# The last two key tiles of each attention head as one step

## What was changed

The list of steps ends at key tile `4i + 2`. That step holds the score matmuls of both tiles `4i + 2` (256 columns) and `4i + 3` (128 columns), side by side in one bank, with one signal behind the second. One VectorE instruction adds the triangle to columns 0 to 127 and 256 to 383. ScalarE waits once, takes the same pieces of columns as before, writes both parts into one probability tile and signals once; TensorE then makes the two plus one products with V. A head has `4i + 3` steps in place of `4i + 4`, in all 1152 in place of 1280, and `plan_steps`, the order of the banks and the distances in steps (`LAG`, the six probability tiles) follow the new list. No matmul, no transpose and no exponential is added or left out.

```diff
@@ -79,6 +79,11 @@
         subs.append((q - qg0, q_hi - q, kt * 128 - (q_hi - 1)))
         q = q_hi
     return qs, 512 - qs, subs
+
+
+def parts(i, kt):
+
+    return ((kt, 0), (kt + 1, 256)) if kt == 4 * i + 2 else ((kt, 0),)
 
 
 def _plan_ebias():
@@ -260,7 +265,7 @@
 
 HEADS = head_order(0) + head_order(1)
 HEAD_AT = {x: n for n, x in enumerate(HEADS)}
-STEPS = {P: [(i, h, kt) for i, h in head_order(P) for kt in range(4 * i + 4)]
+STEPS = {P: [(i, h, kt) for i, h in head_order(P) for kt in range(4 * i + 3)]
          for P in (0, 1)}
 STEP_BASE = {0: 0, 1: len(STEPS[0])}
 DIAG = []
@@ -284,7 +289,7 @@
     for _j in range(_n + LAG + 3):
         if _j >= LAG + 3:
             _i, _h, _kt = STEPS[_P][_j - LAG - 3]
-            if _kt == 4 * _i + 3:
+            if _kt == 4 * _i + 2:
                 BACK_BANK[HEAD_AT[_i, _h]] = SB[_at % 3]
                 _at += 1
         if _j < _n:
@@ -304,9 +309,10 @@
     end = last - TAIL - 2
     act, pe = [], []
     for i, h, kt in steps:
-        _, wd, subs = _subtiles(h, i, kt)
-        act.append(sum(0.15 + w / 930 for _, w, _ in subs))
-        pe.append(wd / 2400 + min(4, 4 * i + 4 - kt) * 0.0565)
+        act.append(sum(0.15 + w / 930 for k, _ in parts(i, kt)
+                       for _, w, _ in _subtiles(h, i, k)[2]))
+        pe.append(sum(_subtiles(h, i, k)[1] / 2400
+                      + min(4, 4 * i + 4 - k) * 0.0565 for k, _ in parts(i, kt)))
     left, spare = sum(act), sum(pe)
     out = {}
     begin = KEEP * NE_U if P == 0 else 5 * NE_U
@@ -866,26 +872,26 @@
 
                 def pv(P, j):
                     i, h, kt = STEPS[P][j]
-                    qs, wd, _ = _subtiles(h, i, kt)
                     g = STEP_BASE[P] + j
                     hh = HEAD_AT[i, h]
                     tw.wait_ge(sEXP, g + 1)
-                    q0 = max(0, kt - 4 * i)
-                    for qt in range(q0, 4):
-                        b = pv_bank(hh, qt // 2)
-                        if kt == 0 and qt % 2 == 0:
-                            bank(b)
-                        m = t.matmul(pb[b][:, (qt % 2) * 256:(qt % 2) * 256 + 129],
-                                     PT[:, g % NPT,
-                                        qt * 128 - qs:qt * 128 - qs + 128],
-                                     Vb[:, kt, 0:129],
-                                     start=(kt == 0 and qt % 2 == 0),
-                                     stop=(kt == 4 * i + qt),
-                                     skip_group_check=True)
+                    for key, at in parts(i, kt):
+                        qs = _subtiles(h, i, key)[0] - at
+                        for qt in range(max(0, key - 4 * i), 4):
+                            b = pv_bank(hh, qt // 2)
+                            if key == 0 and qt % 2 == 0:
+                                bank(b)
+                            m = t.matmul(
+                                pb[b][:, (qt % 2) * 256:(qt % 2) * 256 + 129],
+                                PT[:, g % NPT, qt * 128 - qs:qt * 128 - qs + 128],
+                                Vb[:, key, 0:129],
+                                start=(key == 0 and qt % 2 == 0),
+                                stop=(key == 4 * i + qt),
+                                skip_group_check=True)
                     m.then_inc(sPV, 1)
                     if kt == 4 * i + 1:
                         free[pv_bank(hh, 0)] = (sATe, 2 * hh + 1)
-                    if kt == 4 * i + 3:
+                    if kt == 4 * i + 2:
                         free[pv_bank(hh, 1)] = (sATe, 2 * hh + 2)
 
                 def back(i, h):
@@ -905,20 +911,23 @@
                         pv(P, j - LAG)
                     if LAG + 3 <= j < n + LAG + 3:
                         i, h, kt = steps[j - LAG - 3]
-                        if kt == 4 * i + 3:
+                        if kt == 4 * i + 2:
                             back(i, h)
                     if j >= n:
                         return
                     i, h, kt = steps[j]
-                    qs, wd, _ = _subtiles(h, i, kt)
                     g = STEP_BASE[P] + j
                     tw.wait_ge((sEvA, sEvD)[P], UNIT_OF[i, h + 2] + 1)
                     b = SCORE_BANK[g]
                     bank(b)
-                    t.matmul(pb[b][:, 0:wd],
-                             KT[:, kt * 128:(kt + 1) * 128],
-                             qf(i, h)[:, qs:TB],
-                             start=True, stop=True).then_inc(sST, 1)
+                    for key, at in parts(i, kt):
+                        qs, wd, _ = _subtiles(h, i, key)
+                        m = t.matmul(pb[b][:, at:at + wd],
+                                     KT[:, key * 128:(key + 1) * 128],
+                                     qf(i, h)[:, qs:TB],
+                                     start=(key == kt), stop=True,
+                                     skip_group_check=True)
+                    m.then_inc(sST, 1)
                     free[b] = (sEXP, g + 1)
 
                 def transposes(kind, i, tl, quarters=range(4)):
@@ -1408,11 +1417,20 @@
                         if kt >= 4 * i:
                             b = SCORE_BANK[g]
                             vw.wait_ge(sST, g + 1)
-                            v.tensor_tensor(pb[b][:, 0:128], pb[b][:, 0:128],
-                                            tri[:], ALU.add).then_inc(sMSK, 1)
+                            if kt == 4 * i + 2:
+                                both = pb[b][:, :].rearrange(
+                                    "p (x n) -> p x n", x=2)[:, :, 0:128]
+                                v.tensor_tensor(
+                                    both, both,
+                                    tri[:, :].rearrange("p (x n) -> p x n", x=1
+                                                        ).broadcast_to([128, 2, 128]),
+                                    ALU.add).then_inc(sMSK, 1)
+                            else:
+                                v.tensor_tensor(pb[b][:, 0:128], pb[b][:, 0:128],
+                                                tri[:], ALU.add).then_inc(sMSK, 1)
                     if LAG <= j < n + LAG:
                         i, h, kt = steps[j - LAG]
-                        if kt in (4 * i + 1, 4 * i + 3):
+                        if kt in (4 * i + 1, 4 * i + 2):
                             hh = HEAD_AT[i, h]
                             z = 0 if kt == 4 * i + 1 else 1
                             vw.wait_ge(sPV, STEP_BASE[P] + j - LAG + 1)
@@ -1717,18 +1735,19 @@
 
                 def exps(P, j):
                     i, h, kt = STEPS[P][j]
-                    qs, wd, subs = _subtiles(h, i, kt)
                     g = STEP_BASE[P] + j
                     sw.wait_ge(sST, g + 1)
                     if kt >= 4 * i:
                         sw.wait_ge(sMSK, DIAG[g])
                     if g >= NPT:
                         sw.wait_ge(sPV, g - NPT + 1)
-                    for off, w, delta in subs:
-                        col = EB_COLS[h, delta]
-                        m = s.activation(PT[:, g % NPT, off:off + w],
-                                         pb[SCORE_BANK[g]][:, off:off + w],
-                                         AF.Exp, bias=eb[:, col:col + 1], scale=SCALE)
+                    for key, at in parts(i, kt):
+                        for off, w, delta in _subtiles(h, i, key)[2]:
+                            col = EB_COLS[h, delta]
+                            lo, hi = at + off, at + off + w
+                            m = s.activation(PT[:, g % NPT, lo:hi],
+                                             pb[SCORE_BANK[g]][:, lo:hi], AF.Exp,
+                                             bias=eb[:, col:col + 1], scale=SCALE)
                     m.then_inc(sEXP, 1)
 
                 def due(P, at):
```

## What the kernel has to compute

```python
x = x + layernorm(attn(layernorm(x)))     # x: (8, 2048, 4096), one sequence per core
x = x + layernorm(ffn(layernorm(x)))      # three 4096x4096 products with weights of +1 and -1

# attn: 32 query heads of 128, one shared key head and one shared value head
qkv = h @ Wqkv                            # Wqkv: 4096 x (4096 + 2*128)
scores = einsum('bqhd,bkd->bhqk', q, k) * 128 ** -0.5
scores = where(k_pos <= q_pos, scores + slope[h] * (k_pos - q_pos), -1e30)
attn = einsum('bhqk,bkd->bqhd', softmax(scores), v) @ Wo
```

## Where the time went without the edit

| | before |
|---|---|
| time, median of 3 runs | 4945.17 us (4885.39 to 5244.27) |
| profiled execution, span of its slowest core | 4886.0 us |
| the 8 cores in it | 4864.2 to 4886.0 us |
| granted TensorE clock, die 0 and die 1 | 0.997, 0.997 |
| busy: PE, PEld, DVE, ACT, POOL | 98%, 71%, 46%, 27%, 7% |
| chain that ended last | PE 93%, DMA 3%, DVE 2%, issue 1%, ACT 1% |
| score matmuls (L918), 1280 weight loads | first at 113.5 us, last at 2022.5 us |
| masking adds (L1411) | 512 |

### One profiled run, no edit

One profiled execution on the slowest core, in us unless ns is written; L12 is line 12 of the kernel. 1 busy time (PEld: TensorE's weight loads), 2 busy tenths in 40 slices (PEclk: granted clock), 3 DMA queues, 4 the chain that ended last, 5 costly groups with the idle time before them and its releaser, 6 DMA issues.

```text
span 4886.0 us, 101527 instructions; the slowest of 8 cores (4864.2 to 4886.0 us)
## 1 busy us (share of the span) xinstructions
PE 4764.4 (98%) x37848; PEld 3451.7 (71%) x38018; DVE 2242.5 (46%) x5110; ACT 1335.7 (27%) x3297; POOL 360.8 (7%) x655
## 2 busy tenths in 40 slices
PE   6999999999999999999999999999999999999998
PEld 4555569987555666788888864888548885488853
DVE  5244443324555444343234446654466444664434
ACT  3555541112888888511100001000010000100001
POOL 1011111111110000111100000000000000000000
PEclk9999999999999999999999999999999999999999
DMA  9465558777876454899755578775677657776566
GB/s 223 84 127 113 106 124 173 158 153 162 183 165 139 95 104 89 184 178 187 125 160 152 151 213 247 220 217 152 209 249 224 212 152 227 236 238 198 152 209 220
DMA packets 412818, 843.82 MB, mean 173 GB/s; under 512 B 37043, under 2 KB 131380, under 8 KB 391604
## 3 DMA queue, kind: packets, MB, share of 16 engines
q1 hardware_dynamic: 318596, 564.11, 38.9%
q0 software_dynamic: 93744, 273.20, 28.2%
HBM read 803.60 MB, written 171.97 MB: 200 GB/s over the span
## 4 chain that ended last, share of the span: by engine, by line
PE 93%; DMA 3%; DVE 2%; issue 1%; ACT 1%; DVEq 1%; SPq 0%; ACTq 0%; POOL 0%; POOLq 0%
PE pb L1063 31%; PE pb L1007 18%; PE pb L963 18%; PE pb L1131 14%; PE pb L878 5%; PE pb L918 4%; DMA ring<-w 1%; PE pb L934 1%; PE pb L1098 1%; PE pb L897 1%; DMA xf<-x 1%; DMA big<-x 1%; PE pb L959 0%; ACT tmp L1729 0%; DMA big<-k 0%
## 5 line engine op out<-in xcount | busy, mean ns | idle before, releaser
L1063 PE MATMUL pb<-big,ring 128*128 128x256 bf16 x14336 | 1571.4, 273 | 12.4 <-ACT tmp L1829 6.9
L1063 PEld LDWEIGHTS pb<-big,ring 128*128 128x128 fp8e4 x14336 | 1402.4, 98 | 181.4 <-issue 17.4
L1729 ACT ACTIVATE tmp<-pb,eb_sb 128x64 bf16<-128x64 f32 (+4 forms) x2720 | 985.8, 440 | 434.1 <-DVE pb L1411 218.3
L963 PE MATMUL pb<-big,ring 128*128 128x512 bf16 x3904 | 1014.4, 379 | 8.2 <-issue 1.2
L1007 PE MATMUL pb<-ring,big 128*128 128x256 bf16 x8192 | 909.7, 273 | 1.9 <-DVE big L1436 1.7
L1007 PEld LDWEIGHTS pb<-ring,big 128*128 128x128 bf16 x8192 | 798.8, 98 | 96.5 <-issue 2.4
L1131 PE MATMUL pb<-ring,big 128*128 128x512 fp8e4 x3360 | 738.6, 380 | 14.0 <-DMA ring<-w 9.5
L1131 PEld LDWEIGHTS pb<-ring,big 128*128 128x128 bf16 x3360 | 326.3, 98 | 403.9 <-issue 24.0
L963 PEld LDWEIGHTS pb<-big,ring 128*128 128x128 bf16 x3904 | 376.9, 98 | 310.3 <-issue 1.6
L878 PEld LDWEIGHTS pb<-Vb,tmp 128*128 128x128 bf16 x4352 | 341.9, 98 | 270.9 <-issue 33.5
L878 PE MATMUL pb<-Vb,tmp 128*128 128x129 bf16 x4352 | 455.4, 220 | 10.9 <-ACT tmp L1729 9.4
(11 more groups left out here) (138 smaller groups left out, 2653.8 us busy)
## 6 DMA issues: line engine op xcount, KB each, us to landing
ring<-w SPq DMA_DIRECT2D x1364, 256.0 KB, 3.1
ring<-wo POOLq DMA_DIRECT2D x256, 256.0 KB, 5.9
ring<-wq POOLq DMA_DIRECT2D x248, 256.0 KB, 5.1
w<-big SPq DMA_DIRECT2D x59, 896.0 KB, 7.3
big<-k SPq DMA_DIRECT2D x96, 512.0 KB, 8.2
w<-xf SPq DMA_DIRECT2D x37, 896.0 KB, 6.3
xf<-x POOLq DMA_DIRECT2D x28, 1024.0 KB, 9.4
xf<-x SPq DMA_DIRECT2D x26, 1024.0 KB, 12.1
```

Of the source, the lines that this page charges most:

```text
L963: m = t.matmul(pb[b][:, :].rearrange("p (t n) -> p t n", t=4), w, xn_moving(i, c), start=(c == 0), stop=(c == 31))
L1063: m = t.matmul(half2(bk), piece8(n)[:, c * 128:(c + 1) * 128], op_moving(src, SLOT_OF[k], c), start=(c == 0 and k in (0, 1, 2, 6)), stop=( ...
L1729: m = s.activation(PT[:, g % NPT, off:off + w], pb[SCORE_BANK[g]][:, off:off + w], AF.Exp, bias=eb[:, col:col + 1], scale=SCALE)
```

## Forecast, written ahead of the run

The prediction took TensorE, busy for 98% of the span, to bound the kernel. From 4886 us, 0 to -5 us for the change and some 10 us for the median gave 4893 us, between 4862 and 4955 us.

## Timing with the edit

The kernel needs nearly the same time, 0.47% less.

| | before | after |
|---|---|---|
| time, median of 9 runs | 5120.4 us (4878.69 to 5549.87) | 4958.24 us (4858.77 to 5616.0) |
| ratio | | 0.9953, 95% interval 0.9937 to 0.9969 |
| profiled execution, slowest core | 4886.0 us | 4857.2 us |
| its 8 cores | 4864.2 to 4886.0 us | 4843.5 to 4857.2 us |

Both medians are lifted by executions in which the cores of a die had a lower granted clock; the ratio is of undisturbed executions, and there the change takes 0.3% to 0.6% off, about 23 us of 4880.

What follows compares the result with a forecast made beforehand.

Steps and rivals of the forecast that it cites:

- TensorE bounds the passes: Where the change acts, TensorE is busy for 98% of the span; the change takes no matmul and no column from it.
- a hand-over between dense work and a step costs nothing: On TensorE, nothing lies between dense matmuls and a step's pieces, so one hand-over less per head saves about nothing.
- VectorE saves 22 us off the path: Masking adds on VectorE, 46% busy: 256 taking 76.3 us become 128 taking 54.3 us, 22 us less, off TensorE's path.
- the size of the waits: TensorE's waits on the path: 7.8 us for exponentials and 5.7 us for VectorE's copy back; merging could take half.
- the direction: Merging could take about 7 us of TensorE's waits or add as much, the three-step pipeline being shorter by one step per head.
- The strongest way to slower: The merged step's exponentials come late behind one signal; TensorE waits 0.5 us in each of 128 heads, 64 us, giving 4950 us.
- Both terms: Hand-overs and waits together at 0 to -5 us on 4886 us, and some 10 us for the median of scattered runs.

## Afterwards

### Why the prediction was wrong

The main cause of the gain: TensorE stalled behind the narrow steps at the end of each head, because the three-step distance from a score to its product with V, and the rotation of the three banks, are counted in steps and not in time. Merging the last two steps took two stalls away. In the second pass the product of the 512-column diagonal tile now starts a median of 2.29 us after its score in place of 1.80 us, and its stalls fell from between 10 and 12 us on a core to at most 1.9. In the first pass the last, 128-column score waited for a bank that VectorE had not yet emptied, 10.0 us on a core; with 1152 steps in place of 1280 the banks fall differently and that stall is gone. All stalls in the distances between the starts of matmuls fell from 34.3 to 12.7 us in the two passes (median of the cores), and the two passes with their Wo slices got 22.7 us shorter.

With a lag of four steps in place of three, which also moves the order of the banks, the kernel before got 16.1 us faster in these passes, so most of the gain comes without merging. With the last two steps planned at one place but not merged, it took 26.2 us more.

- That TensorE bounds the passes, and that no matmul is saved, held. The gain came in TensorE's time, 0.4% to 0.5% of the span.
- That a hand-over between dense work and a step costs nothing held. Starts follow each other at the distance of a full stream, the longer lag brought 16.1 us with all hand-overs in place, and the change in stalls accounts for the change in the passes to 1 us in every run.
- That VectorE saves 22 us off the path: it saved 19.1 us (151.1 to 132.0), and they bring little. With two masking adds in the merged step the ratio to the kernel before was 0.9960, with one 0.9953, and the passes were 3.2 us longer.
- The step that failed first was the size of the waits. The forecast took 7.8 and 5.7 us, the idle time listed for TensorE, as all that there was to win. That list counts idle time only from the end of the last matmul's record, and a record outlasts the distance to the next start: 0.27 against 0.11 us for a score of 256 columns. One stall of 0.39 us was listed as 0.23, one of 0.38 as 0.22, and shorter ones not at all. The stalls in the starts were 34.3 us. The forecast read the list up to 1900 us, and the last score starts at 2022.5 us, which left out 1.6 us of waits for exponentials (9.4 in all). A busy share of 98% hid the stalls: over the cores with all matmul records, the busy time of TensorE itself fell by 9.3 us (median 4769.5 to 4760.2) with the same 38018 matmuls. The Trainium skill, "Perfetto Trace Analysis", section "Per-engine timelines", says that the profiler estimates the end of a TensorE instruction from its size and does not observe it. The trace agrees: on core 0 of the kernel before, a score of 256 columns is recorded with 272 or 273 ns in the 100 cases where the next matmul starts at once and in the 28 where it starts late.
- The second step that failed was the direction. The forecast let the merge add as much waiting as it takes away, about 7 us, because the pipeline of three steps becomes shorter by a step per head. Fewer steps with the same lag make it longer in time, 2.29 us in place of 1.80 in the second pass, as the step that makes the product is no longer the narrow one right behind.
- The strongest way to slower, late exponentials behind one signal, did not come: TensorE's listed wait for exponentials fell from 9.4 to 1.7 us.
- The forecast was 4893 us, between 4862 and 4955: 0 to 5 us of gain, and some 10 us for the median of runs that lie far apart. Both terms were too small. The gain was about 23 us, so four of the nine executions of the kernel after took 4859 to 4861 us, just under the range. The median of all nine, 4958.24 us, lies 99 us above the lowest and just above the range, a scatter that the kernel before has too, with a median of 5120.4 us.

What stays open: merging gives 22.7 us and the longer lag 16.1, and the difference was not taken apart. Some 3 us of it can be the second masking add. With the longer lag, 4.6 to 6.2 us of stall a core sat at the last narrow score of the second pass, whose bank waits for an exponential; that stall is not there after the merge. No run changed the order of the banks alone: with the 128-column steps only held back, in the old order, the stall in the first pass fell from 10.0 to 1.4 us, so more time is enough for it, but the merge changes both.

### What to carry to other kernels

When a software pipeline has its depth in steps, ask how long the shortest run of consecutive steps lasts, not the average one: a wide item followed by narrow ones is where it runs dry. Before merging or splitting steps, see which item now follows which in each buffer of the rotation, and work out the time from the wide item's issue to its use on both sides of the change. Do the same for each buffer. Read stalls of TensorE from the distances between the starts of matmuls or weight loads, against the distance in a full stream; the idle list and the busy share both miss stalls shorter than the tail of a record.

### What the runs showed of the hardware

From the end of an exponential on ScalarE to the start of the product that waited for it there were never less than 0.14 us, and 0.15 us in most of the stalled cases. A masking add of 256 columns in two separated blocks of 128 took 432 ns, close to another add of VectorE on 256 adjacent columns of PSUM (424 ns); two adds of 128 columns one behind the other took 299 and 290 ns.
